# Sums of squares in a graph network's layer: from products with a column of ones to transpositions and a sum along the free axis

## The chip, the cores and the metric

The kernel runs on one core of a Trainium2 chip. The metric is the device time of one execution in microseconds (us), lower is better. The core's engines run side by side and meet through semaphores: PE (TensorE, matrix products), DVE (VectorE), ACT (ScalarE), POOL (GpSimd) and SP (SyncE, which only issues transfers here).

## The reference

Input `x` holds 128 graphs of 64 nodes with 256 features. Four layers follow each other, and each result is added to the layer's input and normalized: attention over each graph, a mean over neighbours with a linear map, two hypergraph convolutions with a layer norm between them, and a gated attention. The change lies in the third layer, in that layer norm:

```python
h = jax.nn.relu(hypergraph_conv(x, adj, W1, b1))   # 512 features per node
h = layer_norm(h, gamma, beta)                     # mean and variance over the 512 features
y = hypergraph_conv(h, adj, W2, b2)
return y + x
```

The variance is taken as the mean of the squares minus the square of the mean, so the kernel needs, for every node, the sum of 512 squares.

## The kernel before

The 8192 nodes are worked through in 16 groups of 512 nodes (`GRP` = 16), a group being `T` = 4 tiles of 128 nodes. A round works on several groups at once, in four streams: `N` is the next group's projections to queries and keys, `A` attention of the group before that, `B` the second and third layer, `D` the fourth layer. The third layer of group g runs in round g of `B`. The first two of these rounds and the last two are written out; the twelve between them are a loop, in which the numbers that semaphores are waited for are computed in registers.

Each engine has its own list of steps (`PE_ORDER`, `DVE_ORDER`, `ACT_ORDER`, `POOL_ORDER`), written out by hand, and works it off strictly in that order in every round. A step waits for what it needs and holds up all that stands behind it on its engine. PE writes into eight banks of 128 x 512 numbers; the banks are handed out in turn, and a fill waits until the fill before it in the same bank was read (`READ_OUT` names the semaphore that tells so).

The steps around the change, in the order in which data flows:

- PE `up` 0 to 3 make the hidden features, transposed: 128 of the 512 features on the partitions, the group's 512 nodes along the free axis. ACT writes their relu to `r[:, i, :]`, splits off a high part (`hid_hi`), DVE the low part (`hid_lo`), and ACT then squares `r[:, i, :]` in place (`sq`).
- POOL `sqsum` 1 to 3 (line 490) add the four squared blocks into `r[:, 0, :]`. What is left is a sum over the 128 partitions.
- PE `stat` (line 1248) makes that sum, for each of the four tiles with the tile of `r` as weights and a column of ones as the moving operand, so that the nodes come to lie on partitions: four columns in a bank.
- DVE `stat` (line 924) scales the four columns and adds the epsilon: `msq`.
- POOL `mean_h` i (lines 497, 501, 504) takes the squared mean off `msq`, bounds it and raises it to the power -0.5. The squared mean comes from an extra column of PE `down` i by way of ACT.
- DVE `evict` i (line 930) scales the product `down` i with it and writes `yw`; PE `hyper` 0 and 1 (line 1258) use `yw`.

What stands next to these steps in the lists and is spoken of below:

- On PE, after `stat`: `turnp` 0 and 1 (line 1106, four transpositions each, of the attention weights), `down` 2, `pv` 0, `down` 3, `out0` 0, `turnp` 2 and 3, `hyper` 0, `pv` 2, `hyper` 1, and then `k` 0 of the next group, a product of `wk` and `xT` (lines 1022 to 1024 by way of `product`).
- On DVE, after `stat`: `scale3` (line 786), `soft` 2 (lines 830 and 832: sums `ssum` and their reciprocals `srec`), `evict` 0, `soft` 3, and `pv` 0 and 1 (line 709, `oT_lo`), for which PE's `out0` 0 waits.
- On POOL, after `sqsum`: `agg3` 3 (lines 467, 470), `mean_h` 0 and 1, `soft` 2 and 3 (lines 529 and 534, each `soft` a multiplication and an addition on the attention weights, for which PE's `turnp` 2 and 3 wait), `mean_h` 2 and 3, and `split_low` (line 522), which writes the low part of the next group's `xT` in two operations. PE's `k` 0 waits for it.

Of the kernel before, what the change touches and what calls it, by code (L numbers as in the profile page):

```python
# [12 lines left out]
ALU = mybir.AluOpType  # L13
ACT = mybir.ActivationFunctionType
AX = mybir.AxisListType
# [5 lines left out]
P = 128  # L21
# [5 lines left out]
HID = 512  # L27
T = 4
# [6 lines left out]
EPS_LN = 1e-5  # L35
# [63 lines left out]
for _s, _n, _i in SCHEDULE:  # L99
# [7 lines left out]
    "mixmat": "mix_ready", "q": "q_ready", "k": "k_ready", "v": "v_ready", "pT": "pT_ready", "oT": "oT_lo",  # L107
    "out0": "sum0_ready", "turn1": "turn1_lo", "y1": "y1_ready", "agg": "agg_out",
    "cnt": "dsum", "sym": "g_ready", "gT": "gT_ready", "spread": "spread_lo",
    "up": "relu_ready", "stat": "msq_ready", "down": "down_ready", "hyper": "sum2_ready", "turn3": "turn3_lo",  # L110
    "qk": "qk_tanh", "y3": "y3_ready", "sim": "sim_ready", "agg3": "agg3_out",
}

# [11 lines left out]
    "csum": 1, "cntmax": 1, "be_ready": 1, "bht_ready": 1, "dsum": 1, "dsign": 2, "dsafe": 1, "drec": 1, "dn_ready": 1,  # L125
    "g_ready": 1, "gT_ready": 1,
    "sum1_ready": 2, "stats1": 4, "mv1": 4, "var1": 2, "rstd1": 2, "x2_ready": 2,
    "spread_hi": 2, "spread_lo": 2, "relu_ready": 4, "hT_hi": 4, "hT_lo": 4, "sq_ready": 4, "sqsum": 3, "msq_ready": 1,
    "mean2_ready": 4, "diff_h": 4, "var_h": 4, "rstd_h": 4, "down_ready": 4,
    "sum2_ready": 2, "stats2": 4, "mv2": 4, "var2": 2, "rstd2": 2, "x3_ready": 2,  # L130
    "z_ready": 2, "gate_ready": 2, "xg_ready": 2, "turn3_hi": 2, "turn3_lo": 2, "qk_tanh": 2, "qk_ready": 2,
# [5 lines left out]
def graph_layers(nc, x, x_t, adj, adj_t, adj_row0, mask_rows, wqkv, w_out, b_out, w_mean_t, w1_t, b1_c, gamma_c, beta_c, w2_t, b2,  # L137
                 wqk_t, bqk_c, wl_t, bl, wr_t, wd_r, bd_r, ident_c, ones3_c, mrow_c, out):
    with ExitStack() as ctx:
        def sb(name, shape, dt=F32):  # L140
            return ctx.enter_context(nc.sbuf_tensor(name, shape, dt))
# [18 lines left out]
        ident = sb("ident", [P, P])  # L160
# [10 lines left out]
        b1c = sb("b1c", [P, HC])  # L171
        one = sb("one", [P, 2])
        msq = sb("msq", [P, T])
        mean2 = sb("mean2", [P, T])
        bqk = sb("bqk", [P, C])
        row0p = sb("row0p", [P, T * GRP, 3], BF16)
# [51 lines left out]
        r = sb("r", [P, T, HID])  # L228
# [37 lines left out]
        SEM = {n: ctx.enter_context(nc.semaphore(n)) for n in PER}  # L266
# [16 lines left out]
        def count(sem, g, k, back=0):  # L283


            n = g * PER[sem] + (k - back * PER[sem])
            return (zero_ready, 6) if isinstance(n, int) and n <= 0 else (SEM[sem], n)

        def apart(eng, g):


            if not isinstance(g, int):
                eng.sem_inc(parted, 1)
# [7 lines left out]
        def bank_of(fill, i):  # L301
            return bank[PLACE[(fill, i)][0]]

        def filled(fill, i, g, back=0):

            b, at = PLACE[(fill, i)]
            own = SEQ[b][at][2]
            ahead = [own - off + (at >= k) for k, (_, _, off) in enumerate(SEQ[b])]
            if not isinstance(g, int):
                return full[b], g * len(ahead) + (sum(ahead) - back * len(ahead))  # L310
            if g < back:
                return zero_ready, 6
            return full[b], sum(min(max(g - back + x, 0), GRP) for x in ahead)

        def emptied(fill, i, g):

            b, at = PLACE[(fill, i)]
            own, back = SEQ[b][at][2], 0
            while True:
                at, back = (at - 1, back) if at else (len(SEQ[b]) - 1, back + 1)  # L320
                f, j, off = SEQ[b][at]
                if not isinstance(g, int) or 0 <= g + own - off - back < GRP:
                    break
                if g + own - back < 0:
                    return zero_ready, 6
            back += off - own
            if f in ("s_even", "s_odd"):
                return count("shift_ready", g, 2 * j + 1 + (f == "s_odd"), back)
            return count(READ_OUT[f], g, j + 1, back)

        def now_full(ins, fill, i):
            ins.then_inc(full[PLACE[(fill, i)][0]], 1)
# [339 lines left out]
        def _(dve):  # L672
# [248 lines left out]
            def stat(g, i):  # L921

                dve.wait_ge(*filled("stat", 0, g))
                dve.tensor_scalar(msq[:, :], bank_of("stat", 0)[:, 0:T], 1.0 / HID, EPS_LN, ALU.mult,
                                  ALU.add).then_inc(SEM["msq_ready"], 1)

            def evict(g, i):

# [48 lines left out]
            def agg3(g, i):  # L977
# [22 lines left out]
                "mask": mask, "mixmat": mixmat, "shift": shift, "soft": soft, "pv": pv, "norm0": norm0,  # L1000
                "graph_a": graph_a, "graph_b": graph_b, "graph_c": graph_c, "agg": agg, "hyper": hyper,
                "hid_lo": hid_lo, "stat": stat, "evict": evict,
                "qk": qk, "y3": y3, "sim": simi, "agg3": agg3, "gated": gated,
                "scale0": scale0,
# [9 lines left out]
        def _(pe):  # L1014
# [227 lines left out]
            def stat(g, i):  # L1242

                pe.wait_ge(*count("sqsum", g, HC - 1))
                pe.wait_ge(*emptied("stat", 0, g))
                apart(pe, g)
                for t in range(T):
                    ins = pe.matmul(bank_of("stat", 0)[:, t:t + 1], r[:, 0, t * P:(t + 1) * P], one[:, 0:1],  # L1248
                                    start=True, stop=True)
                now_full(ins, "stat", 0)  # L1250

            def hyper(g, i):
# [35 lines left out]
            def agg3(g, i):  # L1288
# [11 lines left out]
                "graph_b": graph_b, "graph_c": graph_c, "graph_d": graph_d, "y1": y1, "agg": agg,  # L1300
                "spread": spread, "up": up,
                "down": down, "stat": stat, "hyper": hyper,
                "turn3": lambda g, i: turned("turn3", g, i, xg, "xg_ready", 2),
                "qk": qk, "y3": y3, "sim": simi, "agg3": agg3,
# [44 lines left out]
```

## Time and profile before

| | before |
|---|---|
| median of 3 runs | 1185.63 us (1184.97 to 1186.13) |
| profiled execution, span from first to last instruction | 1182.8 us |
| PE busy | 1127.0 us, 95% of the span |
| PE weight loads busy | 951.4 us, 80% |
| DVE busy | 919.8 us, 78% |
| ACT busy | 595.7 us, 50% |
| POOL busy | 572.5 us, 48% |

The page gives the profiled execution's span, and no other time of that execution. Busy shares are averages over rounds in which several engines are full for a while and idle for a while. A matmul's end is modelled, so the busy time of PE can cover short waits; the starts of matmuls and of weight loads (PEld) are read from the records.

### The profile page before, as it was taken

The numbers are of one execution on the slowest core, as the hardware profiler recorded it, in microseconds if no ns is written. First come the engines' busy times: TensorE is split into PE (matmuls) and PEld (weight loads), VectorE is DVE, ScalarE is ACT, GpSimd is POOL, SyncE is SP. The second block draws the span as 40 slices with busy tenths as digits, with TensorE's granted clock in tenths as the row PEclk, the third lists the DMA queues.
The fourth block names the chain that finished last, engine by engine and source line by source line (L and its number), as shares of the span: only waits on it lengthen the run. The fifth ranks groups of instructions, "written<-read, shape, count | busy, mean of one in ns | idle before, by whom it ended". The sixth has DMA issues, their size and how long they took to land.

```text
span 1182.8 us, 29171 instructions
## 1 busy us (share of the span) xinstructions
PE 1127.0 (95%) x10416; PEld 951.4 (80%) x10416; DVE 919.8 (78%) x2223; ACT 595.7 (50%) x1266; POOL 572.5 (48%) x731
## 2 busy tenths in 40 slices
PE   5889999999999999999999999999999999999875
PEld 4768888888888888888888888888888888888763
DVE  6675887878788887878877788788778878777865
ACT  2536465454646445474544647454464645546331
POOL 2426356382644628264472735537273553826341
PEclk9899999999999999999999999999999999999897
DMA  7010102010010201001020100102001010100000
GB/s 233 24 28 1 46 3 67 1 48 21 22 44 0 67 0 44 22 22 44 0 67 0 43 24 22 44 0 67 0 23 44 18 49 0 42 8 28 2 23 18
DMA packets 52868, 37.22 MB, mean 31 GB/s; under 512 B 28182, under 2 KB 47707, under 8 KB 52827
## 3 DMA queue, kind: packets, MB, share of 16 engines
q1 hardware_dynamic: 51272, 35.09, 9.7%
q10 hardware_dynamic: 1554, 1.58, 0.5%
q8 instruction: 26, 0.43, 0.1%
q14 instruction: 16, 0.12, 0.0%
HBM read 28.27 MB, written 8.39 MB: 31 GB/s over the span
## 4 chain that ended last, share of the span: by engine, by line
PE 90%; DVE 5%; ACT 2%; POOL 1%; issue 1%; DMA 0%; SPq 0%; POOLq 0%; DVEq 0%; ACTq 0%
PE bank L1022 22%; PE bank L1024 21%; PE bank L1023 20%; PE bank L1093 3%; PE bank L1128 3%; PE bank L1163 2%; PE bank L1220 2%; PE bank L1201 2%; PE bank L1106 2%; PE bank L1294 2%; PE bank L1258 2%; DVE oT_lo L709 2%; PE bank L1083 1%; PE bank L1284 1%; PE bank L1248 1%; PE bank L1182 1%
## 5 line engine op out<-in xcount | busy, mean ns | idle before, releaser
L529 POOL TENSOR_TENSOR prob<-prob,srec 128x512 f32<-128x512 f32 x64 | 71.6, 1118 | 146.9 <-DVE srec L832 146.9
L467 POOL TENSOR_SCALAR var<-mv 128x2 f32<-128x2 f32 x128 | 29.0, 227 | 208.6 <-DVE mv L779 208.6
L786 DVE TENSOR_SCALAR x<-x,mv,rstd 128x256 f32<-128x256 f32 x256 | 119.0, 522 | 3.8 <-POOL rstd L470 3.3
L590 ACT ACTIVATE v<-bank 64x256 f32<-64x256 f32 x256 | 96.7, 378 | 17.7 <-PE bank L1024 15.4
L477 POOL TENSOR_TENSOR bhT<-hT,be 128x512 f32<-128x512 f32 x16 | 18.3, 1144 | 168.3 <-PE bank L1172 168.3
L775 DVE BATCH_NORM_STATS2 stats<-x 128x6 f32<-128x256 f32 x256 | 96.4, 418 | 4.4
L470 POOL TENSOR_TENSOR rstd<-var,negh 128x2 f32<-128x2 f32 x128 | 91.1, 712 | 10.7
L534 POOL TENSOR_TENSOR prob<-prob,mix 128x512 f32<-128x512 f32 x64 | 86.7, 1355 | 6.0 <-POOL prob L529 1.9
L918 DVE TENSOR_TENSOR hT_lo<-r,hT_hi 128x512 fp32r<-128x512 f32 x64 | 69.7, 1089 | 22.4 <-ACT hT_hi L633 22.2
L1022 PE MATMUL bank<-wo_hi,oT_hi 128*128 128x256 f32 x256 | 75.1, 293 | 8.9 <-DVE oT_lo L709 8.9
L1022 PE MATMUL bank<-w_hi,hT_hi 128*128 128x258 f32 x256 | 75.8, 296 | 2.7 <-DVE hT_lo L918 2.1
L578 ACT ACTIVATE qT<-bank 128x512 f32<-128x512 f32 x64 | 38.4, 599 | 78.6 <-PE bank L1024 78.6
L578 ACT ACTIVATE yl<-bank 128x256 f32<-128x256 f32 x64 | 24.6, 385 | 105.7 <-PE bank L1024 105.3
L578 ACT ACTIVATE kT<-bank 128x512 f32<-128x512 f32 x64 | 38.2, 598 | 78.6 <-PE bank L1024 78.6
L490 POOL TENSOR_TENSOR r<-r 128x512 f32<-128x512 f32 x48 | 67.1, 1398 | 21.4 <-ACT r L638 18.4
L1024 PE MATMUL bank<-wo_hi,oT_lo 128*128 128x256 f32 x256 | 73.7, 288 | 0.0
L1023 PE MATMUL bank<-wo_lo,oT_hi 128*128 128x256 f32 x256 | 73.4, 287 | 0.0
L1023 PE MATMUL bank<-w_lo,hT_hi 128*128 128x258 f32 x256 | 72.4, 283 | 0.0
L1024 PE MATMUL bank<-w_hi,hT_lo 128*128 128x258 f32 x256 | 72.1, 282 | 0.0
L1022 PE MATMUL bank<-xT_hi,wk_hi 128*128 128x512 f32 x128 | 56.6, 442 | 13.7 <-DVE wk_lo L689 13.1
L578 ACT ACTIVATE pT<-bank 128x512 f32<-128x512 f32 x64 | 34.7, 595 | 59.1 <-PE bank L1106 59.1
L839 DVE TENSOR_TENSOR x<-bank,xin 128x512 f32<-128x512 f32 x32 | 22.1, 691 | 51.0 <-PE bank L1024 51.0
(202 smaller groups left out, 3697.9 us busy)
## 6 DMA issues: line engine op xcount, KB each, us to landing
xTin<-in_x_t SPq DMA_DIRECT2D x32, 256.0 KB, 2.8
xin<-in_x SPq DMA_DIRECT2D x16, 512.0 KB, 3.7
out_x<-x SPq DMA_DIRECT2D x32, 256.0 KB
adjA<-in_adj SPq DMA_DIRECT2D x16, 128.0 KB, 2.5
adjB<-in_adj_t SPq DMA_DIRECT2D x32, 64.0 KB, 3.1
adjC<-in_adj_t SPq DMA_DIRECT2D x32, 64.0 KB, 2.3
r<-in_wqkv ACTq DMA_DIRECT2D x2, 512.0 KB, 4.1
x<-in_wqkv SPq DMA_DIRECT2D x1, 512.0 KB, 8.2
```

Source lines behind the costliest of these rows:

```text
L470: pool.tensor_tensor(rstd[layer][:, lo:hi], var[layer][:, lo:hi], negh[:, lo:hi], ALU.pow).then_inc(SEM[f"rstd{n}"], 1)
L490: pool.tensor_tensor(r[:, 0, :], r[:, 0, :], r[:, i, :], ALU.add).then_inc(SEM["sqsum"], 1)
L529: pool.tensor_tensor(rows_of(u), rows_of(u), srec[:, k, :].rearrange("p (h a) -> p h a", a=1) .broadcast_to([P, 2 * HP, N]), ALU.mult).the ...
L534: pool.tensor_tensor(u, u, mix[:, t:t + 2, :].rearrange("p t (a n) -> p t a n", a=1) .broadcast_to([P, 2, HP, N]), ALU.add).then_inc(SEM[" ...
L578: act.activation(dst, src[:, part], func, **kw).then_inc(SEM[ready], 1)
L590: ins = act.activation(v[e * N:(e + 1) * N, i, gr, :, :], src[gr * N:(gr + 1) * N, e], ACT.Copy)
L775: dve.bn_stats(stats[layer][:, t, :], src[:, t, :]).then_inc(SEM[f"stats{n}"], 1)
L786: ins = dve.tensor_scalar(x[:, t, :], x[:, t, :], mv[layer][:, t, 0:1], rstd[layer][:, t:t + 1], ALU.subtract, ALU.mult)
L918: dve.tensor_tensor(hT[1][:, i, :], r[:, i, :], hT[0][:, i, :].bitcast(F32), ALU.subtract).then_inc(SEM["hT_lo"], 1)
L1022: pe.matmul(out_ap, l[0], rr[0], start=(fresh and j == 0), stop=False, skip_group_check=not fresh)
L1023: pe.matmul(out_ap, l[0], rr[1], start=False, stop=False, skip_group_check=not fresh)
L1024: ins = pe.matmul(out_ap, l[1], rr[0], start=False, stop=(last and j == len(pairs) - 1), skip_group_check=not fresh)
```

## The change

PE's `stat` now transposes the four 128 x 128 tiles of `r[:, 0, :]` into the bank, by products with the identity matrix, where it multiplied them by a column of ones. The bank then holds, for each node on its partition, the 128 numbers per tile that have still to be added. DVE's `stat` adds them with one reduction along the free axis into a new tile `hsum` of 128 x 4, waits for that, and then scales `hsum` into `msq` as before. The bank counts as read when `hsum` is written. No step changes its place in a list.

```diff
@@ READ_OUT and PER
-    "up": "relu_ready", "stat": "msq_ready", "down": "down_ready", ...
+    "up": "relu_ready", "stat": "hsum_ready", "down": "down_ready", ...
-    ... "sqsum": 3, "msq_ready": 1,
+    ... "sqsum": 3, "msq_ready": 1, "hsum_ready": 1,
+        hsum = sb("hsum", [P, T])
@@ DVE
             def stat(g, i):
                 dve.wait_ge(*filled("stat", 0, g))
-                dve.tensor_scalar(msq[:, :], bank_of("stat", 0)[:, 0:T], 1.0 / HID, EPS_LN, ALU.mult,
-                                  ALU.add).then_inc(SEM["msq_ready"], 1)
+                dve.tensor_reduce(hsum[:, :], bank_of("stat", 0)[:, :].rearrange("p (t n) -> p t n", t=T), AX.X,
+                                  ALU.add).then_inc(SEM["hsum_ready"], 1)
+                dve.wait_ge(*count("hsum_ready", g, 1))
+                dve.tensor_scalar(msq[:, :], hsum[:, :], 1.0 / HID, EPS_LN, ALU.mult, ALU.add).then_inc(SEM["msq_ready"], 1)
@@ PE, def stat
                 for t in range(T):
-                    ins = pe.matmul(bank_of("stat", 0)[:, t:t + 1], r[:, 0, t * P:(t + 1) * P], one[:, 0:1],
-                                    start=True, stop=True)
+                    ins = pe.transpose(bank_of("stat", 0)[:, t * P:(t + 1) * P], r[:, 0, t * P:(t + 1) * P], ident[:, :])
                 now_full(ins, "stat", 0)
```

## Rows read from the trace of the kernel before

**Rows 1.** The page: span, and busy time of each engine.
```profile
span 1182.8 us, 29171 instructions
...
PE 1127.0 (95%) x10416; PEld 951.4 (80%) x10416; DVE 919.8 (78%) x2223; ACT 595.7 (50%) x1266; POOL 572.5 (48%) x731
```

**Rows 2.** Instructions of lines 1248 and 1106: duration in ns (least/median/most), first and last start.
```profile
L1248 PE MATMUL bank<-one,r x128: 242/250/272, 105.1 to 1143.6; 128*128 128x1 f32 x128
...
L1106 PE MATMUL bank<-ident,prob x256: 271/273/421, 39.6 to 1091.6; 128*128 128x128 f32 x128
```

**Rows 3.** Groups by shape, DVE: busy us, mean ns | idle before, releaser.
```profile
L822 DVE TENSOR_REDUCE smax<-bank 128x8 f32<-128x512 f32 x64 | 43.7, 683 | 13.8 <-PE bank L1093 13.8
```

**Rows 4.** Timeline of PE around `stat`: start us, us, engine, line, [idle before <-releaser].
```profile
453.20 0.97 PEld L1248 LDWEIGHTS bank<-one,r 128*128 128x128 f32 x8
453.23 1.02 PE L1248 MATMUL bank<-one,r 128*128 128x1 f32 x8
...
454.00 0.94 PEld L1106 LDWEIGHTS bank<-ident,prob 128*128 128x128 f32 x8
454.11 1.07 PE L1106 MATMUL bank<-ident,prob 128*128 128x128 f32 x8
```

**Rows 5.** Timeline of DVE in the same round, from `stat` to `pv`.
```profile
454.29 0.16 DVE L924 TENSOR_SCALAR msq<-bank 128x4 f32<-128x4 f32 x1 [1.09 <-PE bank L1248]
...
455.66 0.68 DVE L830 TENSOR_REDUCE ssum<-prob 128x8 f32<-128x512 f32 x1
456.37 0.20 DVE L832 RECIPROCAL srec<-ssum 128x8 f32<-128x8 f32 x1
...
457.55 0.20 DVE L832 RECIPROCAL srec<-ssum 128x8 f32<-128x8 f32 x1
458.39 1.29 DVE L709 TENSOR_TENSOR oT_lo<-bank,oT_hi 128x512 fp32r<-128x512 f32 x2 [0.63 <-ACT oT_hi L601]
```

**Rows 6.** Timeline of POOL in the same round, from the last `sqsum` to `split_low`.
```profile
451.78 1.30 POOL L490 TENSOR_TENSOR r<-r 128x512 f32<-128x512 f32 x1
...
454.71 0.19 POOL L497 TENSOR_TENSOR var<-msq,mean 128x1 f32<-128x1 f32 x1 [0.65 <-DVE msq L924]
455.09 0.41 POOL L501 TENSOR_SCALAR var<-var 128x1 f32<-128x1 f32 x1 [0.20 <-POOL var L497]
...
456.54 0.22 POOL L501 TENSOR_SCALAR var<-var 128x1 f32<-128x1 f32 x1 [0.20 <-POOL var L497]
...
460.88 1.28 POOL L534 TENSOR_TENSOR prob<-prob,mix 128x512 f32<-128x512 f32 x1
...
464.57 2.51 POOL L522 TENSOR_TENSOR xT_lo<-xTin,xT_hi 128x512 fp32r<-128x512 f32 x2
```

**Rows 7.** Timeline: weight loads in three rounds; POOL's `split_low` in the other two.
```profile
462.58 0.91 PEld L1106 LDWEIGHTS bank<-ident,prob 128*128 128x128 f32 x8
...
467.20 0.19 PEld L1022 LDWEIGHTS bank<-xT_hi,wk_hi 128*128 128x128 f32 x1 [0.46 <-issue]
...
185.18 2.51 POOL L522 TENSOR_TENSOR xT_lo<-xTin,xT_hi 128x512 fp32r<-128x512 f32 x2
...
187.97 0.19 PEld L1022 LDWEIGHTS bank<-xT_hi,wk_hi 128*128 128x128 f32 x1
...
255.22 2.51 POOL L522 TENSOR_TENSOR xT_lo<-xTin,xT_hi 128x512 fp32r<-128x512 f32 x2
...
257.86 0.19 PEld L1022 LDWEIGHTS bank<-xT_hi,wk_hi 128*128 128x128 f32 x1 [0.44 <-issue]
```

**Rows 8.** Timeline of PE: the start of `stat` in three rounds, the last before the loop first.
```profile
174.46 0.38 PE L1248 MATMUL bank<-one,r 128*128 128x1 f32 x2
...
243.87 0.35 PE L1248 MATMUL bank<-one,r 128*128 128x1 f32 x2
...
313.65 0.35 PE L1248 MATMUL bank<-one,r 128*128 128x1 f32 x2
```

**Rows 9.** Timeline of DVE in the last round: `evict` 1.
```profile
1146.60 0.48 DVE L930 SCALAR_TENSOR_TENSOR yw<-bank,rstd,tbc 128x256 f32<-128x256 f32 x1 [0.65 <-POOL rstd L504]
```

More of the change, by code:

```diff
@@ L109 @@
     "cnt": "dsum", "sym": "g_ready", "gT": "gT_ready", "spread": "spread_lo",
-    "up": "relu_ready", "stat": "msq_ready", "down": "down_ready", "hyper": "sum2_ready", "turn3": "turn3_lo",
+    "up": "relu_ready", "stat": "hsum_ready", "down": "down_ready", "hyper": "sum2_ready", "turn3": "turn3_lo",
     "qk": "qk_tanh", "y3": "y3_ready", "sim": "sim_ready", "agg3": "agg3_out",
@@ L127 @@
     "sum1_ready": 2, "stats1": 4, "mv1": 4, "var1": 2, "rstd1": 2, "x2_ready": 2,
-    "spread_hi": 2, "spread_lo": 2, "relu_ready": 4, "hT_hi": 4, "hT_lo": 4, "sq_ready": 4, "sqsum": 3, "msq_ready": 1,
+    "spread_hi": 2, "spread_lo": 2, "relu_ready": 4, "hT_hi": 4, "hT_lo": 4, "sq_ready": 4, "sqsum": 3, "msq_ready": 1, "hsum_ready": 1,
     "mean2_ready": 4, "diff_h": 4, "var_h": 4, "rstd_h": 4, "down_ready": 4,
```

## The prediction

> **What bounds the kernel now.** I read the page's busy times first: PE is busy for 95% of the span, more than any other engine [rows 1], so whatever shortens PE's work looks like gain. That is the reading to distrust, since a matmul's end is modelled and can paint over a wait. So I went on to the lines that the change touches [rows 2], then to one round of the loop in the timeline, engine by engine [rows 4 to 7], and looked there for PE work that starts a fixed time after another engine ends. The round is the one whose `stat` begins at 453.23; rounds two and later of the loop repeat it to a few hundredths.
>
> PE waits for POOL at two places of a round. One is `stat` itself: POOL's last `sqsum` ends at 451.78 + 1.30 = 453.08 and PE's weight load for `stat` starts at 453.20, 0.12 later [rows 4, 6]. The other is the first product of the next group's keys (`k` 0, line 1022, from xT and wk). POOL's two `split_low` operations end at 464.57 + 2.51 = 467.08 and PE's weight load starts at 467.20, again 0.12 later, after 0.46 of an idle weight path [rows 6, 7]. The trace puts that idle down to "issue", but 0.12 is also the distance at `stat`, where PE plainly waits for POOL, and the first of the loop's twelve rounds repeats it: the load starts 257.86 - (255.22 + 2.51) = 0.13 after POOL's end, with 0.44 of idle time before it [rows 7]. In the round before the loop POOL ends at 185.18 + 2.51 = 187.69, the load comes 0.28 later, and there is no idle time [rows 7]: there PE itself was last.
>
> That pair of rounds also prices a late `k` 0. From `stat` to that load it is 187.97 - 174.46 = 13.51 in the one round and 257.86 - 243.87 = 13.99 in the other; from the load to the next `stat` it is 55.90 and 55.79 [rows 7, 8]. So 0.48 more in the first part made the round 0.37 longer (69.41 to 69.78), and the second part is PE's own work. **The bound of a loop round is therefore a circle:** PE's `stat`, DVE's `msq`, POOL from `mean_h` 0 to `split_low`, PE's `k` 0, and PE's work to the next `stat`. POOL is idle for 0.65 before `msq` and, from 454.71 to 467.08, never for more than 0.20 in one place, and that 0.20 is a wait for its own result [rows 6]. It has no slack in which a late `msq` could go away.
>
> **The change part by part.**
>
> *PE, fewer instructions.* A product with the column of ones is two matmuls, each with its weight load: 128 in 16 rounds, 8 a round for four products [rows 2, 4]. `stat` reaches from its first load at 453.20 to 453.23 + 1.02 = 454.25, 1.05 in all [rows 4]. A transposition is one load and one matmul: 256 for the 16 rounds x 4 `turnp` x 4 transpositions [rows 2]. Eight of them take 1.07 [rows 4]; the last is 0.27 long [rows 2], so they step by about 0.11; the first matmul comes 0.11 after its load (454.00, 454.11). Four take 0.11 + 3 x 0.11 + 0.27 = 0.71. The bank is full 1.05 - 0.71 = **0.34 earlier**, and PE is free for `turnp` 0 about 0.4 earlier.
>
> The Trainium skill ("TensorE: Matmul & The Clock Gate", Terms) says that the transpose mode makes FP32 four times as fast. By that the four would take a quarter of the products' eight steps of 0.11, so 0.22 and not 0.44, and the bank would be full another 0.2 earlier. The trace's transpositions, which are FP32 too, step by 0.11, half of the products' time and not a quarter, so the sum goes by the rows.
>
> *DVE, one instruction and one wait more.* The reduction of a bank of 128x512 to 8 values takes 0.683 (`smax`) [rows 3], that of 128x512 in SBUF to 8 sums 0.68 [rows 5]. I take 0.68: the same number of elements, read from a bank as here. DVE's wait for its own result costs 456.37 - (455.66 + 0.68) = 0.03 between `ssum` and `srec`, the same pattern [rows 5]. The `tensor_scalar` stays. Added: 0.68 + 0.03 = **0.71**, bounds 0.68 (the wait free) to 0.88, the upper one if the new wait costs the 0.20 that POOL pays for such a wait [rows 6].
>
> *What is delayed.* `msq` comes 0.71 - 0.34 = **0.37 later** after PE's start of `stat`. Behind it on DVE stand `scale3`, `soft` 2, `evict` 0, `soft` 3 and then `oT_lo`. There DVE now idles for 0.63, for ACT [rows 5]; since ACT follows PE and comes 0.4 earlier, the two meet: `oT_lo` starts at about 457.75 + 0.37 = 458.1 and not 458.39. PE's `out0` 0 keeps 0.3 of its gain, and DVE's delay itself costs nothing. Without that cover it would take `out0` 0.37 back.
>
> POOL has no such cover. All its steps come 0.37 later. Its last addition for `turnp` 2 ends at 460.88 + 1.28 + 0.37 = 462.53, and with 0.12 for the signal PE may load at 462.65. PE loaded at 462.58 before [rows 7] and would now be there at 462.3. So at `turnp` 2 PE's whole gain is already turned into waiting. `split_low` ends at 467.08 + 0.37 = 467.45 and `k` 0 loads at 467.57 in place of 467.20: **0.37 more per round**, and the 55.8 behind it as before.
>
> The new bank contents cost nothing: the bank is next filled by `hyper` 1, behind `turnp` 2 and 3 and `hyper` 0, more than 8 after `stat` [rows 4, 7].
>
> *Sum.* Twelve rounds of the loop: 12 x 0.37 = 4.4. Outside it: the two rounds ahead of the loop lose what POOL's end plus 0.37 overshoots (187.69 + 0.37 + 0.05 - 187.97 = 0.14 in the one that I show), 0.2 together; the round behind the loop has no next `k` 0, so PE keeps its 0.3; in the last round `evict` waits for POOL's `rstd` [rows 9], so the tail takes 0.37. Together +0.2 to +0.3. **4.4 + 0.2 = +4.6.** The profiled span is 1182.8 and would become 1187.4; the median of the timed runs, 1185.63, is 2.8 above that span, and 1185.6 + 4.6 = **1190.2**.
>
> **The rivals.**
>
> *PE's gain is kept (faster).* If the idle time ahead of `k` 0 is PE's own issue, as the trace names it, POOL is not on the circle at that place and PE's saving decides. Its place is `out0` 0 with 0.3 to 0.4 a round, its price 15 x 0.3 to 0.4, about -4.5 to -6: 1180.4. It decides if POOL has 0.7 more of slack than I read, at `turnp` 2 and at `k` 0 both. For it: the name in the trace, and PE at 95%. Against it: the same 0.12 behind POOL as at `stat`, and the shorter round where POOL was early and the idle time was gone. Chance 0.07.
>
> *The delay is smaller (no measurable change).* If POOL's operations shorten when they are moved against DVE's, or the reduction is shorter than its neighbours, less than 0.18 a round is left. The one operation that shows such a stretch is `var` at 455.09, 0.41 where its later repeats take 0.22 [rows 6]; it lies under DVE's `scale3`, which moves with it, so I expect no relief. If it were relieved, 0.37 - 0.19 = 0.18 a round, +2.4: 1188.0. Chance 0.12.
>
> *Transpositions at a quarter.* Bank full another 0.2 earlier, 0.15 to 0.17 a round, 12 x 0.16 + 0.2 = +2.1: 1187.7. This is the mechanism of the sentence on the Trainium skill above; the rows speak against it. Chance 0.01.
>
> *The new wait is dear, or the transpositions are doubled as the products were (slower still).* With 0.20 for the wait, 0.54 a round, +6.6: 1192.2, chance 0.07. If each transposition were two instructions, the change would not do what it says on PE, nothing would offset the reduction, 0.71 a round, about +8.7: 1194.3; the count of 256 speaks against it, chance 0.02.
>
> **How the numbers follow.** My forecast has 0.71 and the rest as given. Its own spread is about 1 to each side: 0.03 in the reduction and 0.05 in the steps make 0.08 x 12, and the runs shown lie within 1.2. The range of 8 in 10 takes in the smaller delay and the dear wait in part: 1187.8 to 1192.4. A measurement here can tell about 0.2%, that is 2.4, from no change. Faster: 0.07. Within 0.2%: 0.12 + 0.01 and a little of the forecast's lower edge, 0.14. Slower: the rest, 0.79.
>
> **What would show it.** Right: a round of 70.15 between one `stat` and the next inside the loop (69.78 now); POOL's idle time before `mean_h` 0 at about 1.0 instead of 0.65; `k` 0 still 0.12 after POOL's `split_low`, the idle time of the weight path before it up from 0.46 to about 0.75; PE's busy time down by some 5 and yet a longer span; `turnp` 2 now starting 0.12 behind POOL. Wrong: if `k` 0 starts well after POOL's end, the circle is another one; if `msq` is delayed by 0.37 and the round stays at 69.8, something between `k` 0 and `stat` had slack that I did not see; if the reduction reads 0.4 instead of 0.68, the size is wrong and not the path.

## The result, and the profile after

The changed kernel takes **1189.63 us** (median of six runs, 1188.79 to 1190.55); the kernel before took 1185.55 in the same comparison (1184.67 to 1186.13). The ratio is 1.0036, with an interval of 1.0026 to 1.0046: 4.1 slower, where the prediction had 4.6. The profiled execution took 1190.55, its span 1188.8, 6.0 more than before. 1.8 of the 6.0 lies ahead of the first `stat` (its first load is at 106.83, before at 105.06). No edited instruction runs in that stretch, and it differs by up to 2.0 among the profiles of the kernel before and of those below that leave it alone. What follows the first `stat` makes 4.2 between the profiles, about the 4.1 between the medians, so the 1.8 is not counted to the change.

The page of the changed kernel: span, busy times, and the chain that ended last.
```profile
span 1188.8 us, 29059 instructions
...
PE 1125.1 (95%) x10352; PEld 945.6 (80%) x10352; DVE 932.1 (78%) x2239; ACT 595.2 (50%) x1266; POOL 571.7 (48%) x731
...
PE 77%; POOL 11%; DVE 5%; issue 4%; ACT 1%; DMA 1%; POOLq 0%; SPq 0%; DVEq 0%; ACTq 0%
```
PE's busy time fell and the span rose. The last row, the shares of the chain, is worth a second look. Before the change it read:
```profile
PE 90%; DVE 5%; ACT 2%; POOL 1%; issue 1%; DMA 0%; SPq 0%; POOLq 0%; DVEq 0%; ACTq 0%
```
POOL had 1% and now has 11%. The wait of `k` 0 for POOL was there before, as the experiments show, but the modelled ends of the products ahead of it covered it (the last of them to 467.15, `k` 0's first product at 467.21), so the chain ran through PE. Of that page alone one would have said that POOL did not matter.

The lines of the change: duration in ns (least/median/most), first and last start.
```profile
L1251 PE MATMUL bank<-ident,r x64: 272/273/332, 106.8 to 1149.1; 128*128 128x128 f32 x64
...
L925 DVE TENSOR_REDUCE hsum<-bank x16: 690/691/694, 107.5 to 1149.4; 128x4 f32<-128x512 f32 x16
...
L928 DVE TENSOR_SCALAR msq<-hsum x16: 169/170/171, 108.3 to 1150.1; 128x4 f32<-128x4 f32 x16
```
These answer to [rows 2, 3]: 64 transpositions where 128 matmuls stood, a reduction of 0.691, and the same small `tensor_scalar` as before.

The round that answers to [rows 4 to 7], whose `stat` now begins at 456.07. PE and its weight path:
```profile
456.07 0.42 PEld L1251 LDWEIGHTS bank<-ident,r 128*128 128x128 f32 x4
456.10 0.63 PE L1251 MATMUL bank<-ident,r 128*128 128x128 f32 x4
...
465.42 1.09 PE L1109 MATMUL bank<-ident,prob 128*128 128x128 f32 x8
...
465.42 0.86 PEld L1109 LDWEIGHTS bank<-ident,prob 128*128 128x128 f32 x8 [0.33 <-POOL prob L535]
...
470.40 0.19 PEld L1025 LDWEIGHTS bank<-xT_hi,wk_hi 128*128 128x128 f32 x1 [0.87 <-issue]
...
470.41 0.49 PE L1025 MATMUL bank<-xT_hi,wk_hi 128*128 128x512 f32 x1 [0.48 <-POOL xT_lo L523]
```
On the weight path the idle time before `k` 0 is still named "issue". At the product itself 0.48 of it now shows past the modelled ends, and there the trace names POOL's `split_low`.

DVE and POOL:
```profile
456.77 0.69 DVE L925 TENSOR_REDUCE hsum<-bank 128x4 f32<-128x512 f32 x1 [0.68 <-PE bank L1251]
457.49 0.17 DVE L928 TENSOR_SCALAR msq<-hsum 128x4 f32<-128x4 f32 x1
...
460.88 1.24 DVE L710 TENSOR_TENSOR oT_lo<-bank,oT_hi 128x512 fp32r<-128x512 f32 x2
...
457.92 0.19 POOL L498 TENSOR_TENSOR var<-msq,mean 128x1 f32<-128x1 f32 x1 [0.98 <-DVE msq L928]
458.30 0.40 POOL L502 TENSOR_SCALAR var<-var 128x1 f32<-128x1 f32 x1 [0.20 <-POOL var L498]
...
464.08 1.28 POOL L535 TENSOR_TENSOR prob<-prob,mix 128x512 f32<-128x512 f32 x1
...
467.77 2.51 POOL L523 TENSOR_TENSOR xT_lo<-xTin,xT_hi 128x512 fp32r<-128x512 f32 x2
```
Read down from `stat`'s first load. The bank is full at 456.10 + 0.63 = 456.73, 0.66 later (1.05 before [rows 4]): 0.40 gained, by 0.658 and 1.055. `msq` is ready at 457.66, 1.59 later; before it was 454.45 - 453.20 = 1.25 [rows 4, 5]: 0.34 lost. POOL's idle time before `mean_h` 0 goes from 0.65 to 0.98, POOL ends `split_low` at 470.28, and `k` 0 loads 0.12 behind it, 14.33 after `stat` (14.00 before [rows 4, 7]).

The next two starts of `stat` that answer to [rows 8], the first of them the loop's first:
```profile
245.85 0.41 PE L1251 MATMUL bank<-ident,r 128*128 128x128 f32 x2
...
315.93 0.41 PE L1251 MATMUL bank<-ident,r 128*128 128x128 f32 x2
```
A round of the loop lasts 70.08 here, where it lasted 69.78 [rows 8] and 70.15 was forecast. Over all twelve the mean went from 69.79 to 70.09, 0.30 a round and 3.6 in all. The two rounds ahead of the loop gave 0.2.

### The profile page after: what moved, and what is told of

Same layout as the page of the kernel before. It is cut to its first block, busy times and chain, and to the rows that moved or that the text cites. A ratio compares the mean times of both kernels' runs of the same rounds, so it can differ in the third digit from the quotient of the medians.

```text
span 1188.8 us, 29059 instructions
## 1 busy us (share of the span) xinstructions
PE 1125.1 (95%) x10352; PEld 945.6 (80%) x10352; DVE 932.1 (78%) x2239; ACT 595.2 (50%) x1266; POOL 571.7 (48%) x731
## 4 chain that ended last, share of the span: by engine, by line
PE 77%; POOL 11%; DVE 5%; issue 4%; ACT 1%; DMA 1%; POOLq 0%; SPq 0%; DVEq 0%; ACTq 0%
PE bank L1025 21%; PE bank L1027 19%; PE bank L1026 19%; PE bank L1096 3%; POOL xT_lo L523 3%; PE bank L1166 2%; PE bank L1223 2%; POOL prob L530 2%; PE bank L1204 2%; PE bank L1296 2%; POOL rstd L505 2%; POOL prob L535 2%; PE bank L1286 1%; PE bank L1086 1%; PE bank L1185 1%
```

## The experiments

Two theories are tested. Each experiment is read by its time and by three numbers from its profile: the loop's mean round, `k` 0's load after `stat`'s first, and that load behind POOL's end (of these two the middle value of the twelve rounds). **The circle** (the prediction's): what counts is when `msq` is ready, since POOL passes the delay on to `k` 0. **Load**: DVE's added work or PE's own instructions count as such, and POOL is a bystander. "Before" below is the unchanged kernel on the same chip. The times of e1, e2 and e11 fell into the bands that the circle had been given; e4 and e7 ended 0.3 and 0.5 below theirs, e9 and e10 1.3 and 0.3 above, and e3, e5, e6 and e8 missed by more.

| kernel | us | before | ratio | round | `k` 0 | behind POOL |
|---|---|---|---|---|---|---|
| before (profile) | | | | 69.79 | 14.01 | 0.12 |
| after (profile) | 1189.63 | 1185.55 | 1.0036 | 70.09 | 14.33 | 0.12 |
| e1 sum behind `msq` | 1185.91 | 1184.66 | 1.0010 | 69.79 | 14.03 | 0.12 |
| e2 sum ahead of `msq` | 1194.57 | 1184.66 | 1.0089 | 70.46 | 14.70 | 0.12 |
| e3 transpositions alone | 1178.16 | 1184.66 | 0.9946 | 69.38 | 13.61 | 0.12 |
| e4 sum in halves | 1185.02 | 1184.66 | 1.0003 | 69.78 | 14.02 | 0.12 |
| e5 before, `split_low` on DVE | 1191.95 | 1184.93 | 1.0051 | 69.53 | 13.63 | does not follow it |
| e6 after, `split_low` on DVE | 1197.76 | 1184.93 | 1.0107 | 70.10 | 14.24 | does not follow it |
| e7 after, scaling folded away | 1186.30 | 1184.93 | 1.0010 | 69.88 | 14.10 | 0.12 |
| e8 e7, `split_low` on DVE | 1196.12 | 1184.93 | 1.0088 | 69.95 | 14.06 | does not follow it |
| e9 before, `mean_h` in pairs | 1181.57 | 1185.37 | 0.9973 | 69.45 | 13.56 | 1.48 |
| e10 after, `mean_h` in pairs | 1175.80 | 1185.37 | 0.9919 | 69.02 | 13.15 | 0.74 |
| e11 e7 with pairs | 1174.55 | 1185.37 | 0.9910 | 69.01 | 13.11 | 0.91 |

**e1 and e2: the same work, behind or ahead.** A reduction of `ident` that nobody reads goes into the kernel before, once behind `msq` and once ahead of it.
The first:
```diff
 dve.wait_ge(*filled("stat", 0, g))
 dve.tensor_scalar(msq[:, :], bank_of("stat", 0)[:, 0:T], 1.0 / HID, EPS_LN, ALU.mult, ALU.add)...
+dve.tensor_reduce(hsum[:, :], ident[:, :]...broadcast_to([P, T, P]), AX.X, ALU.add).then_inc(SEM["hsum_ready"], 1)
```
The second:
```diff
 dve.wait_ge(*filled("stat", 0, g))
+dve.tensor_reduce(hsum[:, :], ident[:, :]...broadcast_to([P, T, P]), AX.X, ALU.add).then_inc(SEM["hsum_ready"], 1)
+dve.wait_ge(*count("hsum_ready", g, 1))
 dve.tensor_scalar(msq[:, :], bank_of("stat", 0)[:, 0:T], 1.0 / HID, EPS_LN, ALU.mult, ALU.add)...
```


> The kernel before, with products and the column of ones as they were, and one reduction of 128x512 (of the constant identity, into a tile nobody reads) added on DVE right behind msq: the change's DVE work without its delay of msq. If POOL's chain from msq to split_low sets the round, nothing on that chain moves: 1185.0 to 1186.5, a loop round of 69.8, k 0 still 0.12 behind POOL. If DVE's added time costs as such, 0.7 in each of 12 to 16 rounds: 1194 to 1197. If only PE's work counts, 1185.6.

> The same added reduction ahead of msq, behind the wait for the bank, with DVE's wait for its own result: the change's delay of msq without PE's saving. If POOL's chain sets the round: msq 0.70 later, k 0 0.70 later, a loop round of 70.5, 12 x 0.70 = 8.4 and up to 0.7 in the rounds outside the loop: 1194.0 to 1194.7. If DVE's added time costs as such: 1194 to 1197 as in the run with the sum behind, so the two runs together tell these apart. If only PE's work counts: 1185.6.

The round with the sum behind, DVE, POOL and weight path in turn:
```profile
594.57 0.16 DVE L925 TENSOR_SCALAR msq<-bank 128x4 f32<-128x4 f32 x1 [1.07 <-PE bank L1251]
594.64 0.68 DVE L927 TENSOR_REDUCE hsum<-ident 128x4 f32<-128x512 f32 x1
...
604.87 2.52 POOL L523 TENSOR_TENSOR xT_lo<-xTin,xT_hi 128x512 fp32r<-128x512 f32 x2
...
607.51 0.19 PEld L1025 LDWEIGHTS bank<-xT_hi,wk_hi 128*128 128x128 f32 x1 [0.47 <-issue]
```
And with the sum ahead:
```profile
599.20 0.69 DVE L925 TENSOR_REDUCE hsum<-ident 128x4 f32<-128x512 f32 x1 [1.08 <-PE bank L1252]
599.92 0.16 DVE L928 TENSOR_SCALAR msq<-bank 128x4 f32<-128x4 f32 x1
...
610.18 2.51 POOL L523 TENSOR_TENSOR xT_lo<-xTin,xT_hi 128x512 fp32r<-128x512 f32 x2
...
612.81 0.19 PEld L1026 LDWEIGHTS bank<-xT_hi,wk_hi 128*128 128x128 f32 x1 [0.86 <-issue]
```
Behind `msq` the 0.68 costs the round nothing; ahead of it, with its wait, it costs 0.67 a round, 12 x 0.67 = 8.0 of the 9.9 measured. DVE's work as such is free here and the place of it is the price: load falls for DVE. In both, `k` 0 stays 0.12 behind POOL. Two leftovers: e1's median is 1.25 up without any change in the loop, and e2's 9.9 is above what the loop explains. In their profiles the stretch ahead of the first `stat`, which the edits leave alone, is 0.73 and 1.48 longer than in that of the kernel before; why, and whether the medians have it too, stayed open.

**e3: the gain alone.** PE transposes, and nobody adds: `msq` reads columns of the bank, so the sums are left out.
```diff
-ins = pe.matmul(bank_of("stat", 0)[:, t:t + 1], r[:, 0, t * P:(t + 1) * P], one[:, 0:1], start=True, stop=True)
+ins = pe.transpose(bank_of("stat", 0)[:, t * P:(t + 1) * P], r[:, 0, t * P:(t + 1) * P], ident[:, :])
```


> The kernel before with PE's four transpositions in place of the products and no reduction: msq is made from the first four columns of the bank, so the sum of squares is left out and the output is not the reference's. PE's saving alone. If POOL's chain sets the round: msq 0.36 earlier, POOL and k 0 too, 12 x 0.36 = 4.3 less and some 0.5 outside the loop: 1180.8 to 1181.5, k 0 still 0.12 behind POOL. If PE's own time is the bound: 0.4 to 0.5 in 16 rounds, 1177.5 to 1179.2, and k 0 no longer behind POOL. If transpositions cost PE more than they save: 1185.6 or more.


```profile
601.01 2.52 POOL L522 TENSOR_TENSOR xT_lo<-xTin,xT_hi 128x512 fp32r<-128x512 f32 x2
...
603.65 0.19 PEld L1022 LDWEIGHTS bank<-xT_hi,wk_hi 128*128 128x128 f32 x1 [0.53 <-issue]
```
The time fell by 6.5, into the band that had been written down for PE's own time and not for the circle. By the time alone the rival would have won. The rows decide otherwise: the load is still 603.65 - 603.53 = 0.12 behind POOL, and it comes 0.40 earlier because `msq` does. Between the two profiles the span fell by 6.8: the first `stat` came 0.2 later, the loop gave 12 x 0.404 = 4.85, the two rounds ahead of it 0.9, and everything from the fifteenth `stat` on 1.2, which scatters (below). The circle was right and its size too small: the bank is full 0.40 earlier, not 0.34. Together e2 and e3 give the change: + 0.67 - 0.40 = 0.27 a round, 0.30 measured.

**e4 and e7: two doses in between.** e4 adds and scales two tiles at a time, so that POOL can begin after the first half; the bank counts as read with the second. e7 drops the `tensor_scalar`: ScalarE's square carries the scale, POOL's `tensor_scalar` the small constant. Both are shown against the changed kernel.
```diff
+for k in range(2):
+    dve.tensor_reduce(hsum[:, 2 * k:2 * k + 2], src[:, 2 * k:2 * k + 2, :], AX.X, ALU.add)...
+    dve.wait_ge(*count("hsum_ready", g, k + 1))
+    dve.tensor_scalar(msq[:, 2 * k:2 * k + 2], hsum[:, 2 * k:2 * k + 2], 1.0 / HID, EPS_LN, ALU.mult, ALU.add)...
...
+pool.wait_ge(*count("msq_ready", g, i // 2 + 1))
```
```diff
-dve.tensor_reduce(hsum[:, :], ...)
-dve.wait_ge(*count("hsum_ready", g, 1))
-dve.tensor_scalar(msq[:, :], hsum[:, :], 1.0 / HID, EPS_LN, ALU.mult, ALU.add)...
+dve.tensor_reduce(msq[:, :], ...)
...
-act.activation(r[:, i, :], r[:, i, :], ACT.Square)...
+act.activation(r[:, i, :], r[:, i, :], ACT.Square, scale=float(HID) ** -0.5)...
...
-pool.tensor_scalar(var[4][:, i:i + 1], var[4][:, i:i + 1], EPS_LN, None, ALU.max)...
+pool.tensor_scalar(var[4][:, i:i + 1], var[4][:, i:i + 1], EPS_LN, EPS_LN, ALU.add, ALU.max)...
```


> The changed kernel with the sum and the scaling done in two halves, tiles 0 and 1 first; POOL's mean_h 0 and 1 wait for the first half only. DVE has more to do (four instructions for two, some 0.25 more), msq for mean_h 0 is there after half a reduction: 0.30 to 0.34 earlier than in the changed kernel, about where it was before the change. If POOL's chain from the first msq sets the round: 1185.3 to 1186.3, a loop round of 69.8. If DVE's time as such sets it: 1192 to 1193. If PE's saving now comes through after all: 1181.

> The changed kernel without the scaling on DVE: ACT's square carries the factor, POOL's line 502 adds the epsilon in the same instruction, and the reduction writes msq itself. The wait for hsum and the tensor_scalar go, 0.03 + 0.17 = 0.20: msq 0.12 later than before the change and not 0.32. If POOL's chain sets the round: 12 x 0.12 = 1.4, 1186.8 to 1187.5. If the reduction alone is what costs, wherever msq stands: 1189.6.

DVE and weight path of the kernel with halves:
```profile
594.93 0.42 DVE L927 TENSOR_REDUCE hsum<-bank 128x2 f32<-128x256 f32 x1 [0.68 <-PE bank L1254]
595.39 0.17 DVE L930 TENSOR_SCALAR msq<-hsum 128x2 f32<-128x2 f32 x1
...
608.26 0.19 PEld L1028 LDWEIGHTS bank<-xT_hi,wk_hi 128*128 128x128 f32 x1 [0.63 <-issue]
```
Half the reduction takes 0.42, 0.27 less than the whole. `k` 0 comes back to 14.02 and the round to 69.78, as before the change, although DVE now does more work than in the changed kernel. e7 leaves 0.09 a round, 12 x 0.09 = 1.1 of the 1.4 measured. Delay of `msq` and time of the round move together in all these kernels.

**e5, e6 and e8: take POOL off the path, the wrong way.** `split_low` goes from POOL to DVE, between `evict` 1 and `norm0`, in the kernel before (e5), after (e6) and in e7 (e8). If POOL's end binds `k` 0, the change should then lose its price.
```diff
-("N", "split_low", 0), ("A", "norm0", 0), ("B", "gate", 0), ...
+("A", "norm0", 0), ("B", "gate", 0), ...
...
-("A", "pv", 1), ("B", "evict", 1), ("A", "norm0", 0), ...
+("A", "pv", 1), ("B", "evict", 1), ("N", "split_low", 0), ("A", "norm0", 0), ...
```


> The kernel before with split_low moved from POOL to DVE, ahead of norm0 0, where DVE idles 2.8 for PE's out0: POOL's last step ahead of k 0 is taken off the circle. If POOL holds k 0 up: k 0 comes 13.51 to 13.55 after stat and not 14.01, no idle time of the weight path ahead of it, a loop round of 69.3 to 69.4, 12 x 0.4 to 0.5: 1179.8 to 1181.0. If the idle time ahead of k 0 is PE's own issue, it stays: 1185.6. If DVE's added 2 us per round cost as such: over 1186.

> The changed kernel with split_low moved to DVE in the same way. If the change costs by way of POOL and k 0, it costs hardly anything here: only turnp 2 still waits for POOL, 0 to 0.1 a round more than in the kernel before with this move: 1180 to 1182, within 1.2 of that kernel. If the change costs by DVE's added time, it costs the same 4 here: 1184 to 1185. If PE's saving comes through once POOL is off the circle: 1175 to 1177.

> The run without the scaling and the move of split_low to DVE together. turnp 2 waits for POOL 0.2 less: 0 to 0.2 a round better than the changed kernel with the move alone, 1178.5 to 1181.

All three times missed by far (only e8's lead over e6, 0.15 a round, came as expected), for two reasons. The first is at the start of the program, where DVE splits weights: the view of waits of e6 has one wait of 20.7 for the first `split_low`, and the first `stat` starts at 115.1 (e5: 114.7, e8: 114.9), 9.7 to 10.1 later than in the kernel before.
```profile
PE bank L1025 <- DVE xT_lo L927: 20.7, 1, 20.7
...
PE bank L1109 <- POOL prob L528: 10.4, 12, 0.9
```
The second row is the other reason: twelve waits, one a round, at `turnp` 2. The timeline of that place in e6, DVE, POOL, weight path:
```profile
610.55 2.22 DVE L927 TENSOR_TENSOR xT_lo<-xTin,xT_hi 128x512 fp32r<-128x512 f32 x2 [0.27 <-ACT xT_hi L567]
...
608.36 1.04 POOL L523 TENSOR_TENSOR prob<-prob,srec 128x512 f32<-128x512 f32 x1
609.48 1.28 POOL L528 TENSOR_TENSOR prob<-prob,mix 128x512 f32<-128x512 f32 x1
610.72 1.50 POOL L523 TENSOR_TENSOR prob<-prob,srec 128x512 f32<-128x512 f32 x1
612.29 1.60 POOL L528 TENSOR_TENSOR prob<-prob,mix 128x512 f32<-128x512 f32 x1
...
613.94 0.86 PEld L1109 LDWEIGHTS bank<-ident,prob 128*128 128x128 f32 x8 [1.08 <-POOL prob L528]
...
618.08 0.19 PEld L1025 LDWEIGHTS bank<-xT_hi,wk_hi 128*128 128x128 f32 x1
```
`k` 0 is free of its idle time, but POOL's second pair of operations is 0.46 and 0.32 longer than its first while DVE subtracts, and `turnp` 2 waits 1.08 for it. So the delay of `msq` still reaches PE through POOL, one station earlier. After `stat`, POOL's last addition ends 0.77 later in e6 than in e5; 0.33 of that is there at the end of the first pair, and the rest comes from a longer overlap with DVE. e6's round is 0.57 longer than e5's. These three do not test what they were made for. e5's own round, 0.26 shorter than before without POOL in front of `k` 0, speaks for the circle. A version with the startup mended was not tried.

**e9, e10 and e11: shorten POOL's own chain.** `mean_h` handles two tiles at once, six operations fewer a round. e9 is the kernel before with it, e10 the changed kernel, e11 is e7 with it.
```diff
+if i % 2 == 0:
+    return
+at, k = slice(i - 1, i + 1), i // 2
...
-pool.tensor_tensor(var[4][:, i:i + 1], msq[:, i:i + 1], mean2[:, i:i + 1], ALU.subtract)...
+pool.tensor_tensor(var[4][:, at], msq[:, at], mean2[:, at], ALU.subtract)...
...
-dve.wait_ge(*count("rstd_h", g, i + 1))
+dve.wait_ge(*count("rstd_h", g, i // 2 + 1))
```


> The kernel before with POOL's mean_h done for two tiles at a time: three operations for tiles 0 and 1 together, three for 2 and 3, in place of twelve. POOL's way from msq to split_low is some 2.4 shorter, with no more work for DVE. If POOL holds k 0 up: k 0 no longer behind POOL, 13.5 after stat, a loop round of 69.3, 12 x 0.46 = 5.5: 1178.8 to 1180.3. If the idle time ahead of k 0 is PE's own issue: 1185.

> The changed kernel with mean_h in pairs in the same way. If POOL's chain alone made the change cost 4, the sign turns: with POOL out of the way at turnp 2 and at k 0, PE keeps what out0 keeps, 0.3 to 0.4 a round, in 15 rounds, less 0.3 in the tail: 4 to 6 under the kernel before with pairs, 1173.5 to 1175.5. If the change costs by DVE's added time: 4 over it, 1183 to 1184.

> The changed kernel with mean_h in pairs and without DVE's scaling (the factor in ACT's square, the epsilon in POOL's line 502). DVE reaches oT_lo 0.2 earlier, where it meets ACT: 0 to 0.1 a round better than with pairs alone, 1172 to 1175.5. If POOL still held something up, 0.2 a round, 2.5 better.

POOL and weight path of e9:
```profile
600.97 2.51 POOL L525 TENSOR_TENSOR xT_lo<-xTin,xT_hi 128x512 fp32r<-128x512 f32 x2
...
604.96 0.19 PEld L1025 LDWEIGHTS bank<-xT_hi,wk_hi 128*128 128x128 f32 x1
605.17 0.19 PEld L1026 LDWEIGHTS bank<-xT_lo,wk_hi 128*128 128x128 f32 x1
```
And of e10:
```profile
591.52 0.20 POOL L501 TENSOR_TENSOR var<-msq,mean 128x2 f32<-128x2 f32 x1 [0.94 <-DVE msq L931]
592.39 0.77 POOL L508 TENSOR_TENSOR rstd<-var,negh 128x2 f32<-128x2 f32 x1
593.51 1.05 POOL L533 TENSOR_TENSOR prob<-prob,srec 128x512 f32<-128x512 f32 x1 [0.34 <-DVE srec L836]
...
599.62 2.51 POOL L526 TENSOR_TENSOR xT_lo<-xTin,xT_hi 128x512 fp32r<-128x512 f32 x2
...
602.87 0.19 PEld L1028 LDWEIGHTS bank<-xT_hi,wk_hi 128*128 128x128 f32 x1
```
This is the cleanest test. In e10 POOL ends 0.74 ahead of `k` 0 (602.87 - 602.13; in e9 1.48), the idle time there is gone, and POOL even waits 0.34 for DVE, so it has slack. At `turnp` 2 POOL's addition ends 0.39 ahead of PE's load (598.29, 598.68; in e9 1.14). With that slack **the sign of the change turns**: e10 is 5.8 faster than e9, 0.44 a round (12 x 0.44 = 5.2), where without the pairs it was 4.1 slower. PE's shorter `stat` is then kept. e11 is the fastest kernel of all, 1174.55, with a ratio of 0.9910 (0.9895 to 0.9926) to the kernel before.

## Why the prediction held, and which terms were off

**The circle: shown.** e1 and e2 show that the place of the sum and not its work is the price; e3, e4 and e7 move `msq` and the round together; e9 and e10 show that the price is gone once POOL has slack. The rival that took "issue" at its word, and had 1180.4, described what happens from e9 to e10: e9 has more than the 0.7 of added slack that it asked for at both places (0.42 to 1.14 at `turnp` 2, 0.12 to 1.48 at `k` 0), and its 0.3 to 0.4 a round measured 0.44.

**The bank full 0.34 earlier: mis-sized, 0.40.** The prediction took 0.11 from load to first matmul from `turnp`, where the load runs ahead under `stat`'s last steps [rows 4]. Behind a wait the first transposition starts 0.03 after its load.

**DVE's added 0.71: 0.73.** The reduction took 0.691 for 0.68, its wait the 0.03 forecast, the `tensor_scalar` 0.01 more than before. So `msq` came 0.34 later and not 0.37, `k` 0 by 0.32, a round by 0.30. The loop's term was 4.4 and measured 3.6; this is the largest error in the sum. That the total still came to 4.1 for 4.6 is in part luck: what lies outside the loop made up 0.3 of it, and not for the reasons forecast (below).

**The cover on DVE: as said.** `oT_lo`'s idle time of 0.63 [rows 5] is gone, and it starts 460.88 - 456.07 = 4.81 after `stat`'s load for 5.19 before. `out0` 0 kept 0.44, where 0.3 was forecast.

**`turnp` 2 waits for POOL: as said, with other small numbers.** It stands idle 0.33, and loads 465.42 - 465.36 = 0.06 after POOL's end, not 0.12. The idle time before `k` 0 rose to 0.87, where 0.75 was forecast: PE loaded `turnp` 2 465.42 - 456.07 = 9.35 after `stat`, where 462.65 - 453.20 = 9.45 was forecast.

**PE's busy time down by 5: wrong.** It fell by 1.9. `stat`'s own rows are 16 x (1.02 - 0.63) = 6.2 shorter, but the wait at `turnp` 2 is painted over: the weight path shows 0.33 of idle time there, while the matmuls of `turnp` 2 follow modelled ends at 465.30 with a gap of only 0.12. Between `stat`'s load and `k` 0's the busy time fell from 13.58 to 13.43.

**Outside the loop: 0.2 forecast, and two of three parts missed.** The medians leave 4.1 - 3.6 = 0.5 for it. The rounds ahead gave the 0.2 forecast. The round behind the loop was to keep 0.3 and took 0.3 more. It did keep it up to the last products ahead of the next `stat` (those of w and hT); then PE ran slower. The windows view of that stretch (PE, weight path, DVE, ACT, POOL busy, granted clock, DMA share, GB/s):
```profile
1146.00:1146.60 0.60, 0.60 (x5) 0.60 (x4) 0.00 (x0) 0.16 (x2) 0.58 (x1) 0.50 0.00 0
1146.60:1147.20 0.60, 0.60 (x5) 0.60 (x5) 0.00 (x0) 0.12 (x1) 0.48 (x1) 0.50 0.00 0
```
The granted clock is 0.50, the 1.2 GHz level, after PE had stood idle for 1.84; the kernel before has the same idle time and then 1.00. The products step by up to 0.22 there instead of 0.12, fifteen of them. It happened in this execution and, of the eleven experiments' profiles, for as long only in e8 and for the last few products in e11, so it is no lasting price. The tail from the last `stat` on was to take 0.37 more and took 0.06: 0.37 is there 3 after `stat`, and 0.04 is left by 27 after it, most of it going at the products of `hT` and `wqk` 20 to 21 after. What absorbs it there was not traced. From the fifteenth `stat` to the end the kernels lie between 100.3 and 102.0, so a term of 0.3 there can't be settled by one profile each.

**The rule on transpositions.** The Trainium skill ("TensorE: Matmul & The Clock Gate", Terms) gives the transpose mode as four times faster for FP32. The four here step by (0.63 - 0.27) / 3 = 0.12, the eight instructions of the products by (1.02 - 0.25) / 7 = 0.11 [rows 2, 4]: half the instructions at about the same step, so half the time and not a quarter. Those products are one column wide; the kernel's products of `bhT` and `hT` are as wide as a transposition, 128 columns, and also take eight instructions for four tiles:
```profile
79.72 1.05 PE L1182 MATMUL bank<-bhT,hT 128*128 128x128 f32 x8
```
They step by (1.05 - 0.27) / 7 = 0.11, so the factor is two at equal width as well. The rival that went by the rule, 1187.7, did not come.

**e9's 0.33 a round, where 0.46 had been worked out.** `k` 0 came 0.44 earlier, but its second weight load followed the first after 0.21 (604.96, 605.17), while after the idle time of the kernel before it follows after 0.11 (467.20, 467.31); from there on the two rounds run alike. So 0.11 of what the wait costs is given back behind it. The prediction's own pair of rounds, 0.48 in the first part for 0.37 in all, has the same step.

The 1.25 of e1 stays open, and with it what lengthens the stretch ahead of the first `stat`.

## What to carry to other kernels

When an edit trades work on one engine for work on another, follow the result and not the load: here 0.40 saved on the busiest engine and 0.73 added to one that is idle for a fifth of its time made every round 0.3 longer, because the result's reader had no slack. The idle time named "issue" that ended a fixed 0.12 after another engine's end, round after round, was a wait for that engine; moving that engine's end (e2, e3, e4) is the test. If the path can be shortened elsewhere (two tiles in one operation, 1.48 of slack for POOL), try the edit again behind that: the same change then gained 5.8.

## What was not expected of the hardware

DVE's subtraction beside POOL's operations lengthened both. Ahead of it POOL's two take 1.04 and 1.28, and DVE's fastest `split_low` operation 0.68; in e6 POOL's took 1.50 and 1.60 and DVE's two 2.22 together. The shorter stretch that ends ahead of the second one shows the first alone:
```profile
610.55 0.77 DVE L927 TENSOR_TENSOR xT_lo<-xTin,xT_hi 128x512 fp32r<-128x512 f32 x1 [0.27 <-ACT xT_hi L567]
```
It started 0.17 ahead of POOL's 1.50 and was hardly disturbed; POOL, with 0.60 of it still to come (to 611.32), lost 0.46. The second DVE one started at 611.24, with 0.98 of POOL's to come (to 612.22), and ended at 612.77: 1.53 - 0.68 = 0.85 lost. POOL's 1.60, with 0.48 of that to come, lost 0.32. All twelve rounds of the loop repeat these durations to 0.03. The Trainium skill ("SBUF — State Buffer", Who interferes with whom) says that the port pair which the two engines share is an exclusive lock, and that a DVE instruction with two SBUF inputs contends with a GpSimd instruction that reads SBUF. This trace agrees: each that came second lost all but 0.13 to 0.16 of what the other still had to do.

A power of two columns on POOL takes 0.77 and 0.72 in e10's two pairs, where one of a single column took 0.56 to 0.60 before, so `mean_h`'s three steps are paid nearly once for two tiles. That is where POOL's slack comes from, and e9, which touches neither PE's nor DVE's work, is 3.8 faster than before by it alone.
